# Two halves of G and V on the front ring's PSUM banks, with new instruction orders

## The chip, the cores and the metric

One core of one Trainium2 chip runs the kernel. The metric is device time in microseconds (us), taken as the median of several runs. One further execution was recorded by the hardware profiler. Its span, from the first to the last instruction, is shorter than its time by what lies around it.

## The reference

The input x is (4, 1024, 256) in fp32. Four sublayers follow each other, each as `x = x + LN(f(LN(x)))`, with a layer norm without weights on both sides of f:

```
l0 (state space):  B = x WB' + bB;  delta = softplus(x Wd' + bd);  dA = exp(A delta);  dB = (dA - 1)/(A + eps) B
                   Ct = cumprod(dA) shifted by one;  s = cumsum(dB / (Ct + eps));  Y = (Ct * Ct * s) Wo' + bo
f0 (linear):       x W' + b + (x V_r) C'
a  (attention):    softmax((x wq')(x wk')' / 4) (x wv'), transposed and reshaped, then wo'
f1 (MLP):          h = bitlinear(x, w_fc) + gate x v' fast_b' u';  bitlinear(relu(h)^2, w_proj)
```

`bitlinear` rounds its weights to -1, 0, 1 times a scale per row.

## The kernel before

The four batches are handled one after the other, but overlapped: while the back of batch b runs (attention and MLP, `a` and `f1`), the front of batch b + 1 runs beside it (`l0`, `f0`, then the normalized and transposed input of attention, and `G` and `V`). Every engine has a list of steps written out by hand for each of three phases: `*_FIRST` (weight preparation and the front of batch 0), `*_STEPS` (the body of a loop that runs three times), and `*_LAST` (the back of batch 3). A step is a name and an index, as `scores.3`. Each engine walks its own list strictly in order, and semaphores make it wait for the others. SP's list orders all DMAs: the loads of x and of the weights, the transposes (`l0_T`, `f0_T`, `a_T`, `f1_T`, `pT`) and the stores. The lists are lines 37 to 120.

The steps that the text speaks of:
- Preparation: `rank_T`, `lin`, `qk`, `o_T`, `ssm_T`, `wo_T` turn weights on TensorE, and ScalarE copies them out of PSUM. `biggest`, `big_max`, `scales` find a scale per weight matrix on VectorE. `w_hi`, `w_lo` split weights into an fp16 pair. `fc_sums`, `pr_sums`, `fc_sign`, `fc_lo`, `pr_scale`, `h_scale` prepare the rounded MLP weights, and `u_T`, `u_fast`, `u_bound` their low-rank part.
- `l0_stat`, `l0_cen`, `l0_hi`, `l0_lo`, `l0_T` normalize a pair of row tiles (index 0 to 3), split them into an fp16 pair and transpose them by DMA. `l0_proj.0` and `.1` project them into the front ring. ScalarE and VectorE then compute `abs exp ln delta cum ct dA den rden num z s w xs`, one chain over the whole sequence, and `l0_out.0` to `.3` multiply `xs` by the output weights. `ysq` and `xsq` are ScalarE's sums of squares, `res` VectorE's residual additions. `f0_out` follows in the same way, then `a_xsq`, `a_hi`, `a_lo`, `a_T`.
- `G.0`, `G.1` (x times wq'wk, half of the output features each) and `V.0`, `V.1` (the values, half of the rows each) fill 1,024 columns of PSUM each. For each, ScalarE copies the high fp16 part out, then VectorE subtracts to get the low part, and with that the place in PSUM is free.
- `scores.j` (128 queries against 1,024 keys) is followed by a row maximum on VectorE (`scores` in its list), an exponential on ScalarE, `ph` (high part, ScalarE), `pl` (low part, VectorE), the DMA transpose `pT.j`, `pv.j` on TensorE, its split (`pv` on ScalarE, then VectorE), and for each two of them `wo` and `a_ysq`, `a_res`.
- `fc.j`, its ReLU on ScalarE (`fc`), squares (`sq`, by turns ScalarE and POOL), their split (`sq_hi`, `sq_lo`), `proj.j`, and the last normalization `f1_ystat`, `f1_norm_y`, `f1_add`.

PSUM has three rings. `ps_S` has two places of two banks each, `ps_T` two of one bank, `ps_F` two of one bank. A step takes the next place of its ring in turn (`S_USE`, `T_USE`, `F_USE`, lines 361 to 364). Before, `G` and `V` all use `ps_S`, in the order `G.0 G.1 V.0 V.1 scores.0 ...`, so that `V.0` waits until VectorE has split `G.0`, and `scores.0` until it has split `V.0`. `ps_F` holds `l0_proj`, `l0_out` and `f0_out` only.

Of the kernel before, what the change touches and what calls it, by code (L numbers as in the profile page):

```python
# [31 lines left out]
def steps(text):  # L32
# [15 lines left out]
    rank_T.0 l0_hi.0 fc_sums.0 o_T.0 l0_hi.1 l0_hi.2 lin.0 l0_hi.3 ssm_T.0 w_hi.0 qk.0 A_exp.0 pr_sums.0 l0_proj.0
    l0_proj.1 abs.0 exp.0 ln.0 A_ln.0 ct.0 dA.0 w_hi.1 u_T.0 wo_T.0 u_fast.0 w_hi.2 w_hi.3 l0_ysq.0 l0_ysq.1 w_hi.4
    f0_xsq.0 f0_xsq.1 l0_ysq.2 f0_hi.0 l0_ysq.3 f0_hi.1 f0_xsq.2 f0_xsq.3 f0_hi.2 f0_hi.3 f0_ysq.0 f0_ysq.1 pr_T.0  # L50
    a_xsq.0 a_xsq.1 f0_ysq.2 a_hi.0 f0_ysq.3 a_xsq.2 a_hi.1 a_xsq.3 a_hi.2 a_hi.3 fc_T.0 pr_scales.0 fc_T.1 pr_T.1
# [1400 lines left out]
```

## Time and profile before

| | us |
|---|---|
| median of 3 runs (lowest to highest) | 545.44 (544.57 to 547.05) |
| the profiled execution's own time | 546.05 |
| its span | 544.0 |
| up to the first `G.0` | 82.91 |
| from `G.0` to `G.0` in the loop | 117.29 |

Busy shares of the span are 86% for TensorE, 73% for ScalarE, 68% for VectorE and 36% for POOL. A busy TensorE is not TensorE at its peak, since matmuls overlap and their ends are modelled. In the view of stretches the columns are the stretch, its length, and for each engine its busy time and number of instructions; then the granted TensorE clock as a share of 2.4 GHz, the busy share of the DMA engines, and the GB/s that they moved. In the timeline each row has its start, how long it lasts, the engine, the line, the operation with output and inputs, shapes and count, and in brackets how long the engine sat idle before and what ended that. Adjacent instructions of a kind are merged into one row.

### The profile page before, as it was taken

The numbers are of one execution on the slowest core, as the hardware profiler recorded it, in microseconds if no ns is written. First come the engines' busy times: TensorE is split into PE (matmuls) and PEld (weight loads), VectorE is DVE, ScalarE is ACT, GpSimd is POOL, SyncE is SP. The second block draws the span as 40 slices with busy tenths as digits, with TensorE's granted clock in tenths as the row PEclk, the third lists the DMA queues.
The fourth block names the chain that finished last, engine by engine and source line by source line (L and its number), as shares of the span: only waits on it lengthen the run. The fifth ranks groups of instructions, "written<-read, shape, count | busy, mean of one in ns | idle before, by whom it ended". The sixth has DMA issues, their size and how long they took to land.

```text
span 544.0 us, 8845 instructions
## 1 busy us (share of the span) xinstructions
PE 469.8 (86%) x2969; PEld 303.7 (56%) x2969; DVE 369.3 (68%) x743; ACT 396.8 (73%) x891; POOL 194.1 (36%) x282
## 2 busy tenths in 40 slices
...
DMA packets 138623, 46.16 MB, mean 85 GB/s; under 512 B 134653, under 2 KB 134846, under 8 KB 138334
## 3 DMA queue, kind: packets, MB, share of 16 engines
q1 hardware_dynamic: 138590, 45.80, 40.4%
...
## 4 chain that ended last, share of the span: by engine, by line
PE 33%; ACT 24%; issue 19%; DVE 16%; DMA 3%; POOL 3%; SPq 1%; POOLq 0%; DVEq 0%; ACTq 0%
PE ps_S L647 14%; PE ps_T L647 12%; ACT xn_f L878 7%; ACT pr L985 4%; DVE nmax L1277 3%; ACT r L995 3%; PE ps_F L691 3%; ACT xn_b L878 2%; ACT xn_f L890 2%; DMA xb<-in_v_o_weights 2%; DVE st_l L1175 2%; ACT pr L991 2%; DVE r L1297 1%; DVE ph L1273 1%; PE ps_F L647 1%
## 5 line engine op out<-in xcount | busy, mean ns | idle before, releaser
L647 PE MATMUL ps_T<-vv,pT 128*128 128x256 f16 x768 | 88.9, 273 | 5.9 <-DVE xb L1191 5.3
L647 PE MATMUL ps_S<-xT_a,gT 128*128 128x512 f16 x384 | 87.1, 379 | 5.4 <-ACT pr L954 5.3
L647 PE MATMUL ps_S<-xT_b,w_fc 128*128 128x512 f16 x384 | 85.8, 379 | 2.0 <-DMA xT_b<-xn_b 2.0
L647 PEld LDWEIGHTS ps_T<-vv,pT 128*128 128x128 f16 x768 | 74.9, 98 | 20.0 <-issue 7.4
L647 PEld LDWEIGHTS ps_S<-xT_a,gT 128*128 128x128 f16 x384 | 36.1, 98 | 51.2 <-ACT pr L954 10.7
L647 PEld LDWEIGHTS ps_S<-xT_b,w_fc 128*128 128x128 f16 x384 | 36.7, 98 | 46.1 <-issue 3.5
L647 PE MATMUL ps_T<-t_pr,r 128*128 128x256 f16 x512 | 57.1, 273 | 2.3 <-DVE r L1297 2.3
L954 ACT ACTIVATE pr<-ps_S,nmax,c_qk 128x1024 f32<-128x1024 f32 x32 | 38.5, 1202 | 25.5 <-DVE nmax L1280 24.8
L647 PEld LDWEIGHTS ps_T<-t_pr,r 128*128 128x128 f16 x512 | 49.9, 98 | 9.7 <-DVE r L1297 3.2
L1273 DVE TENSOR_TENSOR ph<-pr,ph 128x1024 f16<-128x1024 f32 x32 | 38.7, 1211 | 10.6 <-ACT ph L961 10.6
L1362 POOL TENSOR_TENSOR rs_f<-ms_f,half_neg 128x2 f32<-128x2 f32 x32 | 26.0, 811 | 48.0 <-ACT xn_b L878 29.0
L1297 DVE TENSOR_TENSOR r<-pr,r 128x1024 f16<-128x1024 f32 x24 | 28.8, 1224 | 18.6 <-ACT r L995 18.6
L1277 DVE TENSOR_REDUCE nmax<-ps_S 128x1 f32<-128x1024 f32 x32 | 38.9, 1214 | 2.6 <-PE ps_S L647 2.3
L961 ACT ACTIVATE ph<-pr 128x1024 f16<-128x1024 f32 x32 | 33.6, 1049 | 7.0 <-DMA pT<-ph 6.8
L1362 POOL TENSOR_TENSOR rs_ay<-ms_ay,half_neg 128x2 f32<-128x2 f32 x16 | 11.3, 707 | 73.2 <-ACT xn_b L878 73.2
L647 PE MATMUL ps_T<-w_o,on 128*128 128x256 f16 x192 | 25.3, 285 | 11.0 <-DVE on L1288 11.0
L878 ACT ACTIVATE xn_f<-ps_F,root_eps 128x256 f32<-128x256 f32 x64 | 30.2, 491 | 4.5 <-PE ps_F L647 2.3
L973 ACT ACTIVATE xn_b<-xn_b,mb_f1y,rs_f1y 128x256 f32<-128x256 f32 x32 | 17.4, 593 | 20.9 <-POOL mb_f1y L1394 20.9
L1386 POOL TENSOR_TENSOR pre<-ct,ssm_eps 128x512 f32<-128x512 f32 x4 | 4.2, 1040 | 77.8 <-ACT ct L915 77.8
L985 ACT ACTIVATE pr<-ps_S,sc_rl 128x512 f32<-128x512 f32 x48 | 31.1, 725 | 0.0
L1191 DVE SCALAR_TENSOR_TENSOR xf<-ps_F,rs_f0y,xin 128x256 f32<-128x256 f32 x32 | 14.0, 477 | 22.0 <-POOL rs_f0y L1362 22.0
L647 PEld LDWEIGHTS ps_T<-w_o,on 128*128 128x128 f16 x192 | 18.9, 102 | 17.5 <-DVE on L1288 10.5
...
## 6 DMA issues: line engine op xcount, KB each, us to landing
...
r<-in_w_fc SPq DMA_DIRECT2D x1, 1024.0 KB, 4.8
r<-in_w_proj SPq DMA_DIRECT2D x1, 1024.0 KB, 8.7
...
xT_f<-xn_f SPq DMA_TRANSPOSE x32, 3.3
pT<-ph SPq DMA_TRANSPOSE x32, 4.3
```

Source lines behind the costliest of these rows:

```text
L647: last = pe.matmul(dst, lhsT, rhs, start=(n == 0), stop=(n == len(terms) - 1))
L691: last = pe.matmul(F_bank(s)[:, t * D:(t + 1) * D], xs[:, first:first + 4 * (P - 1) + 1:4], wo_ssm[:, :], start=True, stop=True)
L878: last = act.activation(unused[:, 2 * j + n, :], i, ACT.Square, bias=bias, scale=1.0 / 16, accum_out=ms[kind][:, t:t + 1])
L954: act.activation(pr[:, j % 2, :], S_bank(s).rearrange("p a n -> p (a n)"), ACT.Exp, bias=nmax[:, j:j + 1], scale=c_qk[:, 0:1], accum_out=r ...
L961: act.activation(ph[:, j % 2, HI, :], pr[:, j % 2, :], ACT.Copy).then_inc(p_hi, 1)
L973: last = act.activation(y_b[:, t, :], y_b[:, t, :], ACT.Identity, bias=mb[:, t:t + 1], scale=rs["f1y"][:, t:t + 1])
L985: last = act.activation(rl(j)[:, i * 512:(i + 1) * 512], S_bank(s)[:, i, :], ACT.Relu, scale=sc_rl[:, f:f + 1])
L995: act.activation(hidden(HI, j), squares(j), ACT.Copy).then_inc(r2_hi, 1)
L1273: dve.tensor_tensor(ph[:, j % 2, LO, :], pr[:, j % 2, :], ph[:, j % 2, HI, :], ALU.subtract) \
L1277: dve.tensor_reduce(nmax[:, j:j + 1], S_bank(s).rearrange("p a n -> p (a n)"), AX_X, ALU.max, negate=True).then_inc(max_ready, 1)
L1297: dve.tensor_tensor(hidden(LO, j), squares(j), hidden(HI, j), ALU.subtract).then_inc(r2_ready, 1)
L1362: pool.tensor_tensor(tiles(rs[kind], kind, j), tiles(ms[kind], kind, j), half_neg[:, 0:2], ALU.pow) \
```

## The change

`G.1` and `V.1` no longer take places of `ps_S`. Each takes both banks of `ps_F` as one place, after the last `f0_out` in the ring's order. `ps_S` is left with `G.0`, `V.0`, `scores` and `fc`. In `G.1` and `V.1` each half frees its own bank, so that VectorE's split of `V.1` becomes two instructions of 512 columns. All lists of orders are replaced.

```diff
+        F_PAIR = [s for s in PE_STEPS if s in (("G", 1), ("V", 1))]
         F_USE = uses("l0_proj", "l0_out", "f0_out")
-        S_USE = {s: n for n, s in enumerate(list(uses("G", "V")) + list(uses("scores", "fc")))}
+        F_USE.update({s: len(F_USE) + 2 * n for n, s in enumerate(F_PAIR)})
+        S_USE = {s: n for n, s in enumerate([s for s in uses("G", "V") if s not in F_PAIR] +
+                                            list(uses("scores", "fc")))}
...
-        NF, NS, NT = len(F_USE), len(S_USE), len(T_USE)
+        NF, NS, NT = len(F_USE) + len(F_PAIR), len(S_USE), len(T_USE)
...
         def S_bank(s):
-            return ps_S[:, S_USE[s] % 2]
+            return ps_F[:, :, :] if s in F_PAIR else ps_S[:, S_USE[s] % 2]
+
+        def pair_full(b, s):
+
+            if s in F_PAIR:
+                return F_full, b * NF + F_USE[s] + 2
+            return S_full, b * NS + S_USE[s] + 1
...
+            def pair_wait(b, s):
+                if s in F_PAIR:
+                    ring_wait(b, F_free, NF, [F_USE[s], F_USE[s] + 1], [])
+                else:
+                    S_wait(b, s)
+
+            def pair_done(b, s):
+                if s in F_PAIR:
+                    ring_wait(b, F_free, NF, [], [F_USE[s], F_USE[s] + 1])
+                else:
+                    S_done(b, s)
...
                 if step == "V":
                     dve.wait_ge(V_hi, b * 2 + j + 1)
-                    dve.tensor_tensor(values(LO, j), S_bank(s), values(HI, j), ALU.subtract) \
-                       .then_inc(S_free[S_USE[s] % 2], 1)
+                    if s in F_PAIR:
+                        for h in range(2):
+                            lo, hi = (values(part, j)[:, h:h + 1, :] for part in (LO, HI))
+                            dve.tensor_tensor(lo, S_bank(s)[:, h:h + 1, :], hi, ALU.subtract).then_inc(F_free[h], 1)
+                    else:
+                        dve.tensor_tensor(values(LO, j), S_bank(s), values(HI, j), ALU.subtract) \
+                           .then_inc(S_free[S_USE[s] % 2], 1)
```

TensorE's `G` and `V` wait by `pair_wait` and mark each half full, `scores.0` and `pv.0` wait by `pair_done` for the splits of `G` and `V`, and ScalarE waits by `pair_full`. The first `G.0` of all now waits for both of the last two preparation copies.

The orders that the prediction speaks of, whole or from the step on that matters:

```diff
 PE_FIRST
-    rank_T.0 o_T.0 lin.0 qk.0 ssm_T.0 l0_proj.0 big_T.0 l0_proj.1 big_all.0 u_T.0 u_fast.0 wo_T.0 l0_out.0 l0_out.1
-    l0_out.2 l0_out.3 u_bound.0 pr_T.0 f0_out.0 f0_out.1 f0_out.2 f0_out.3 pr_scales.0 fc_T.0 fc_T.1 pr_T.1 G.0 G.1
+    rank_T.0 qk.0 lin.0 ssm_T.0 o_T.0 wo_T.0 l0_proj.0 l0_proj.1 big_T.0 big_all.0 u_T.0 u_fast.0 u_bound.0 l0_out.0
+    l0_out.1 pr_T.0 l0_out.2 l0_out.3 f0_out.0 f0_out.1 pr_scales.0 f0_out.2 f0_out.3 fc_T.0 pr_T.1 fc_T.1 G.0 G.1
 PE_STEPS
-    scores.0 scores.1 scores.2 scores.3 scores.4 pv.0 l0_proj.0 scores.5 l0_proj.1 pv.1 pv.2 scores.6 wo.0 scores.7
-    pv.3 pv.4 wo.1 l0_out.0 pv.5 l0_out.1 l0_out.2 wo.2 pv.6 l0_out.3 pv.7 fc.0 wo.3 f0_out.0 fc.1 fc.2 f0_out.1
+    scores.0 scores.1 scores.2 scores.3 scores.4 pv.0 l0_proj.0 l0_proj.1 scores.5 pv.1 scores.6 wo.0 pv.2 scores.7
+    pv.3 pv.4 wo.1 l0_out.0 l0_out.1 pv.5 l0_out.2 wo.2 pv.6 l0_out.3 pv.7 f0_out.0 wo.3 fc.0 fc.1 f0_out.1 fc.2
 ACT_STEPS
-    scores.0 ph.0 scores.1 l0_hi.0 l0_hi.1 ph.1 scores.2 ph.2 l0_hi.2 l0_hi.3 scores.3 l0_proj.0 scores.4 pv.0 ph.3
-    l0_proj.1 abs.0 exp.0 pv.1 ln.0 ph.4 pv.2 scores.5 ct.0 ph.5 dA.0 a_ysq.0 pv.3 scores.6 f1_xsq.0 ph.6 scores.7
+    scores.0 ph.0 l0_hi.0 scores.1 l0_hi.1 scores.2 l0_hi.2 l0_hi.3 ph.1 ph.2 scores.3 pv.0 l0_proj.0 scores.4
+    l0_proj.1 ph.3 abs.0 exp.0 ln.0 pv.1 ph.4 ct.0 scores.5 a_ysq.0 dA.0 ph.5 pv.2 scores.6 f1_xsq.0 pv.3 ph.6
...
-    f1_norm_y.0 G.0 f1_norm_y.1 G.1 f1_norm_y.2 V.0 V.1 f1_norm_y.3
+    f1_norm_y.0 G.0 G.1 f1_norm_y.1 f1_norm_y.2 V.0 V.1 f1_norm_y.3
 DVE_FIRST
-    l0_lo.1 l0_lo.2 l0_lo.3 w_lo.0 biggest.0 u_gate.0 big_max.0 scales.0 rows.0 delta.0 A_coef.0 cum.0 v_max.0
-    l0_proj.0 l0_proj.1 pr_scale.0 rden.0 num.0 z.0 s.0 w.0 xs.0 pr_sign.0 l0_res.0 l0_res.1 w_lo.1 f0_lo.0 l0_res.2
...
-    a_lo.2 a_lo.3 w_lo.2 fc_lo.0 w_lo.3 G.0 G.1 w_lo.4 V.0 fc_lo.1 V.1
+    l0_lo.2 l0_lo.3 fc_scale.0 w_lo.0 biggest.0 big_max.0 u_gate.0 pr_scale.0 l0_proj.0 scales.0 l0_proj.1 delta.0
+    A_coef.0 cum.0 rows.0 rden.0 num.0 z.0 s.0 w.0 xs.0 pr_sign.0 l0_res.0 l0_res.1 w_lo.1 f0_lo.0 u_bound.0 f0_lo.1
...
+    a_lo.3 w_lo.3 fc_lo.0 G.0 G.1 w_lo.4 fc_lo.1 h_scale.0 V.0 V.1
 DVE_STEPS
-    l0_stat.0 scores.0 l0_stat.1 scores.1 l0_stat.2 pl.0 scores.2 l0_stat.3 l0_lo.0 l0_lo.1 pl.1 scores.3 l0_lo.2
-    l0_lo.3 pl.2 scores.4 rinv.0 pl.3 rinv.1 l0_proj.0 pv.0 scores.5 rinv.2 l0_proj.1 pv.1 delta.0 rinv.3 rinv.4
-    cum.0 pl.4 pv.2 scores.6 rden.0 num.0 a_res.0 z.0 pl.5 s.0 scores.7 w.0 pv.3 xs.0 pv.4 pl.6 a_res.1 rinv.5
+    l0_stat.0 l0_stat.1 scores.0 l0_stat.2 scores.1 l0_stat.3 pl.0 scores.2 l0_lo.0 l0_lo.1 scores.3 l0_lo.2 l0_lo.3
+    rinv.0 rinv.1 pl.1 pl.2 scores.4 rinv.2 rinv.3 l0_proj.0 l0_proj.1 pv.0 rinv.4 scores.5 pl.3 delta.0 pv.1 cum.0
+    pl.4 scores.6 rden.0 a_res.0 num.0 pv.2 z.0 pl.5 s.0 pv.3 w.0 rinv.5 xs.0 scores.7 pv.4 pl.6 rinv.6 l0_res.0
 SP_FIRST
-    w_fc.0 x.0 w_lin.0 w_pr.0 w_vo.0 w_low.0 w_ssm.0 w_qk.0 w_rows.0 l0_T.0 l0_T.1 l0_T.2 l0_T.3 f0_T.0 f0_T.1
+    x.0 w_ssm.0 w_lin.0 w_low.0 w_qk.0 w_rows.0 w_vo.0 w_fc.0 w_pr.0 l0_T.0 l0_T.1 l0_T.2 l0_T.3 f0_T.0 f0_T.1
 SP_STEPS
-    pT.0 l0_T.0 l0_T.1 pT.1 l0_T.2 l0_T.3 pT.2 pT.3 pT.4 pT.5 pT.6 pT.7 f1_T.0 f1_T.1 f0_T.0 f1_T.2 f0_T.1 f0_T.2
-    f1_T.3 f0_T.3 load.0 a_T.0 a_T.1 a_T.2 a_T.3 store.0 store.1
+    pT.0 l0_T.0 l0_T.1 l0_T.2 l0_T.3 pT.1 pT.2 pT.3 pT.4 pT.5 pT.6 pT.7 f0_T.0 f1_T.0 f1_T.1 f0_T.1 f1_T.2 f0_T.2
+    f0_T.3 f1_T.3 a_T.0 load.0 a_T.1 a_T.2 a_T.3 store.0 store.1
 DVE_LAST
-    scores.0 rinv.0 scores.1 pl.0 scores.2 scores.3 rinv.1 pl.1 pl.2 scores.4 pv.0 rinv.2 rinv.3 pl.3 pv.1 scores.5
-    pv.2 pl.4 scores.6 a_res.0 pl.5 pv.3 scores.7 rinv.4 pl.6 pv.4 rinv.5 pl.7 a_res.1 rinv.6 pv.5 f1_lo.0 a_res.2
+    scores.0 scores.1 rinv.0 pl.0 scores.2 pl.1 scores.3 scores.4 pl.2 pv.0 rinv.1 rinv.2 pv.1 pl.3 scores.5 rinv.3
+    a_res.0 pl.4 scores.6 pl.5 pv.2 f1_lo.0 scores.7 rinv.4 pv.3 pl.6 rinv.5 rinv.6 pv.4 pl.7 a_res.1 pv.5 a_res.2
```

## Rows read from the trace of the kernel before

**Rows 1.** The page, its first part: busy us, share of the span, instructions.
```profile
PE 469.8 (86%) x2969; PEld 303.7 (56%) x2969; DVE 369.3 (68%) x743; ACT 396.8 (73%) x891; POOL 194.1 (36%) x282
```

**Rows 2.** Stretches: preparation, its `l0_out`, and two parts of a turn.
```profile
29.00:47.70 18.70, 6.23 (x16) 1.60 (x14) 17.97 (x36) 10.42 (x15) 6.84 (x4) 0.57 0.00 0
47.70:61.20 13.50, 12.26 (x29) 6.94 (x30) 8.84 (x16) 11.24 (x39) 4.86 (x7) 0.50 0.12 23
...
214.30:264.50 50.20, 42.51 (x260) 25.75 (x259) 41.96 (x76) 35.73 (x62) 12.94 (x16) 0.97 0.49 95
264.50:312.40 47.90, 47.23 (x319) 32.25 (x317) 29.57 (x55) 47.82 (x131) 23.07 (x25) 1.00 0.39 79
```

**Rows 3.** The page, DMA issues: count, KB each, us from issue to landing.
```profile
r<-in_w_fc SPq DMA_DIRECT2D x1, 1024.0 KB, 4.8
```

**Rows 4.** Timeline of the opening: start, us, engine, line, operation, wait before.
```profile
0.72 0.40 SPq L482 DMA_DIRECT2D r<-in_w_fc  x1
...
6.80 0.75 DVE L1175 BATCH_NORM_STATS2 st_l<-xin 128x6 f32<-128x256 f32 x2 [3.86 <-DMA xin<-in_L_attn_x]
...
13.07 3.78 PE L574 MATMUL ps_S<-less_mean,xb 128*128 128x256 f32 x8 [2.09 <-DMA xb<-in_v_o_weights]
...
27.02 1.46 PE L647 MATMUL ps_F<-xT_f,w_ssm 128*128 128x512 f16 x6
...
46.21 1.38 DVE L1253 TENSOR_TENSOR xs<-ct,delta 64x512 f32<-64x512 f32 x2
...
47.69 3.77 PE L691 MATMUL ps_F<-wo_ssm,xs 65*128 65x256 f32 x8 [2.33 <-DVE xs L1253]
...
56.38 3.78 PE L596 MATMUL ps_S<-vv,ones_b 16*128 16x512 f32 x4
...
61.17 1.44 PE L647 MATMUL ps_F<-w_lin,xT_f 128*128 128x256 f16 x6
...
79.64 1.32 SPq L494 DMA_TRANSPOSE xT_a<-xn_f  x1
...
82.91 6.94 PE L647 MATMUL ps_S<-xT_a,m_qk 128*128 128x512 f16 x24 [2.45 <-DMA xT_a<-xn_f]
```

**Rows 5.** Timeline of a turn, from `G.0` to the logarithm.
```profile
203.76 5.34 PE L647 MATMUL ps_S<-xT_a,m_qk 128*128 128x512 f16 x24
...
209.01 5.14 PEld L647 LDWEIGHTS ps_S<-w_v,xT_a 128*128 128x128 f16 x48 [0.40 <-DVE gT L1264]
...
217.61 1.19 DVE L1277 TENSOR_REDUCE nmax<-ps_S 128x1 f32<-128x1024 f32 x1
...
230.06 2.70 SPq L501 DMA_TRANSPOSE pT<-ph  x1
...
237.65 1.46 PE L647 MATMUL ps_F<-xT_f,w_ssm 128*128 128x512 f16 x6 [1.19 <-DMA xT_f<-xn_f]
...
243.55 0.63 ACT L905 ACTIVATE ab<-ab 128x512 f32<-128x512 f32 x1
```

**Rows 6.** Timeline of the same turn, from `cum` to the next `G.0`.
```profile
244.96 1.21 DVE L1226 TENSOR_TENSOR_SCAN cum<-ones_n,delta 128x512 f32<-128x512 f32 x1
...
246.80 1.21 ACT L954 ACTIVATE pr<-ps_S,nmax,c_qk 128x1024 f32<-128x1024 f32 x1
...
260.62 1.37 DVE L1253 TENSOR_TENSOR xs<-ct,delta 64x512 f32<-64x512 f32 x2
...
260.76 2.74 PE L647 MATMUL ps_T<-w_o,on 128*128 128x256 f16 x12 [2.74 <-DVE on L1288]
...
264.58 0.47 ACT L878 ACTIVATE xn_f<-ps_F,root_eps 128x256 f32<-128x256 f32 x1
...
314.05 7.16 PE L647 MATMUL ps_T<-t_pr,r 128*128 128x256 f16 x64 [0.77 <-DVE r L1297]
...
321.05 5.34 PE L647 MATMUL ps_S<-xT_a,m_qk 128*128 128x512 f16 x24
```

**Rows 7.** Timeline of the last part, its last `wo`.
```profile
498.49 1.47 PE L647 MATMUL ps_T<-w_o,on 128*128 128x256 f16 x12 [1.23 <-DVE on L1288]
```

More of the change, by code:

```diff
@@ L46 @@
+    f0_out.2 fc.3 fc.4 f0_out.3 fc.5 fc.6 fc.7 proj.0 proj.1 proj.2 proj.3 G.0 G.1 V.0 V.1
 """)
 ACT_FIRST = steps("""
[L48 to L51, printed above, removed]
@@ L52 @@
-    G.0 G.1 V.0 V.1
+    A_exp.0 l0_hi.0 rank_T.0 l0_hi.1 qk.0 l0_hi.2 l0_hi.3 ssm_T.0 lin.0 fc_sums.0 w_hi.0 o_T.0 pr_sums.0 l0_proj.0
+    l0_proj.1 abs.0 exp.0 ln.0 A_ln.0 w_hi.1 wo_T.0 u_T.0 ct.0 dA.0 u_fast.0 w_hi.2 l0_ysq.0 l0_ysq.1 f0_xsq.0
+    pr_T.0 f0_hi.0 f0_xsq.1 l0_ysq.2 f0_hi.1 l0_ysq.3 f0_xsq.2 f0_xsq.3 f0_hi.2 f0_hi.3 f0_ysq.0 f0_ysq.1
+    pr_scales.0 a_xsq.0 a_xsq.1 f0_ysq.2 f0_ysq.3 a_hi.0 a_xsq.2 a_hi.1 a_xsq.3 a_hi.2 a_hi.3 w_hi.3 pr_T.1 fc_T.0
+    w_hi.4 G.0 G.1 fc_T.1 V.0 V.1
@@ L60 @@
-    sq.4 sq_hi.3 sq_hi.4 sq_hi.5 fc.6 f0_ysq.3 fc.7 sq.6 a_xsq.2 sq_hi.6 sq_hi.7 a_hi.1 a_xsq.3 a_hi.2 a_hi.3
-    f1_norm_y.0 G.0 f1_norm_y.1 G.1 f1_norm_y.2 V.0 V.1 f1_norm_y.3
+    scores.0 ph.0 l0_hi.0 scores.1 l0_hi.1 scores.2 l0_hi.2 l0_hi.3 ph.1 ph.2 scores.3 pv.0 l0_proj.0 scores.4
+    l0_proj.1 ph.3 abs.0 exp.0 ln.0 pv.1 ph.4 ct.0 scores.5 a_ysq.0 dA.0 ph.5 pv.2 scores.6 f1_xsq.0 pv.3 ph.6
+    f1_hi.0 pv.4 a_ysq.1 l0_ysq.0 scores.7 l0_ysq.1 ph.7 pv.5 f0_xsq.0 f1_xsq.1 l0_ysq.2 a_ysq.2 f0_hi.0 f0_xsq.1
@@ L62 @@
+    f1_hi.1 f0_xsq.2 pv.6 l0_ysq.3 f1_xsq.2 f0_hi.1 pv.7 f1_hi.2 f0_xsq.3 f0_ysq.0 a_ysq.3 f0_hi.2 f0_hi.3 fc.0
+    f1_xsq.3 sq.0 f1_hi.3 f0_ysq.1 a_xsq.0 fc.1 sq_hi.0 a_hi.0 fc.2 f0_ysq.2 sq_hi.1 sq.2 fc.3 sq_hi.2 fc.4 a_xsq.1
+    sq_hi.3 fc.5 sq.4 f0_ysq.3 sq_hi.4 fc.6 sq_hi.5 fc.7 sq.6 a_xsq.2 sq_hi.6 sq_hi.7 a_hi.1 a_xsq.3 a_hi.2 a_hi.3
+    f1_norm_y.0 G.0 G.1 f1_norm_y.1 f1_norm_y.2 V.0 V.1 f1_norm_y.3
 """)
 DVE_FIRST = steps("""
-    l0_stat.0 l0_cen.0 l0_stat.1 l0_stat.2 l0_stat.3 l0_lo.0 l0_cen.1 l0_cen.2 l0_cen.3 ssm_norm.0 fc_scale.0
```

82 lines of the change are left out of this document (44 added, 38 removed).

## The prediction

> **What bounds the kernel now.** I read three views in this order. First the page's busy shares: TensorE is busy 86% of the span and ScalarE 73% [rows 1], so neither alone bounds everything. Then the busy time in stretches [rows 2]. It shows four regimes. In the preparation, from 29.0 to 47.7, TensorE is busy 6.23 of 18.70 us and VectorE 17.97: one chain through VectorE sets the time. In the loop's first part (214.3 to 264.5) no engine is full: TensorE 42.51 and ScalarE 35.73 of 50.20. In its second part (264.5 to 312.4) ScalarE is busy 47.82 of 47.90 us: whatever lead or lag ScalarE has at 264.5 is carried to 312.4. After that, `proj`, `G` and `V` run on TensorE. Last the timeline, for where the waits sit [rows 4 to 7]. Three turns of 117.3 us (`G.0` starts at 203.76 and at 321.05 [rows 5, 6]), an opening of 82.91 us up to the first `G.0` [rows 4], and a last part make up the 544.0 us.
>
> The profiled execution took 546.05 us, 2.05 more than its span and 0.6 more than the median of 545.44. I sum against 546.05 and take 0.6 off at the end.
>
> **The change, term by term.** A new order has no row, so I carried each engine's new list forward, step by step, with the durations of the same instructions in the trace of before, and compare with the rows at a few places.
>
> *Opening.* Before, `w_fc` is first in SP's list (issued 0.72, landed 4.8 later [rows 3, 4]) and VectorE waits 3.86 us for x, until 6.80 [rows 4]. With x first, its two halves are 1 MB like `w_fc`, so the second lands about 5.5 and the first about 4.2: the statistics start some 2.6 us earlier. Behind them the weights now come in the order in which TensorE uses them, and the 3.78 us of `o_T`, which started only when its load had landed at 13.07 [rows 4], no longer stand ahead of `lin` and `qk`. Carried forward, `l0_proj.1` ends at 24.6 instead of 28.5 (27.02 + 1.46 [rows 4]). Of these 3.9 us VectorE eats 1.7: `biggest`, `big_max`, `pr_scale` and `scales` now stand ahead of `delta`. So `xs` ends at about 45.4 instead of 47.6 [rows 4], 2.2 earlier. Next, `u_bound`: its 3.78 us at 56.38 stand between `l0_out.3` and `f0_out.0` (61.17) [rows 4]; now it runs before `l0_out.0`, in the stretch where TensorE idles two thirds of the time [rows 2], and costs nothing there. What is then late for `f0_out.0` is the transpose of `f0_lo.0`, which I put at 57.4, so 3.8 ahead. ScalarE's list of squares behind it keeps 2.9 of that, and `fc_sign` (eight VectorE instructions) still delays `f0_res.2`. The last `a_T`, issued at 79.64 before [rows 4], comes at about 75.8 and `G.0` at 79.1 instead of 82.91. Three leftovers (`w_lo.4`, `fc_lo.1`, `h_scale`) now stand ahead of `V.0` on VectorE and take 0.4 back. Term: -3.4 us, between -1.5 (only the weight order helps and the list behind eats the rest) and -5.
>
> *The PSUM places.* `V.0` no longer shares a place with `G.0`; the wait this ends was 0.40 us on the weight load [rows 5], once per stage. The new waits: `G.1` needs both front banks, which `f0_res.3` freed long before, in the middle of `proj`; `V.1` needs `G.1`'s split on VectorE, which by ScalarE's new list (`G.0 G.1` together, `f1_norm_y.1` behind) ends 0.2 before `V.1`'s turn. Behind a late `V.1` stand all of `scores`, and each microsecond it is late counts fully; 0.2 us is thin cover. The split of `V.1` into two 512-wide instructions, each a second issue on VectorE, I bound by 0 and one such instruction's 0.7 us, and take 0.1, since the two 512-wide halves of `G`'s split overlap in their rows. The next `l0_proj.0` waits for them too, 16 us later: nothing. Term: -0.3 per stage, and I count it inside the loop's term.
>
> *The loop.* I count t from the first matmul of `G.0` (203.76 before [rows 5]).
> Loss first: `l0_stat.1` now precedes the first row maximum: 0.95 us, so `nmax.0` starts at t 14.9 instead of 13.9 (217.61 [rows 5]), and the first four exponentials are about 1 us late.
> Gain: `pl.1` and `pT.1` no longer stand ahead of `l0_lo.2` and `l0_T.2`. Before, SP was busy issuing `pT.1` for 2.70 us at 230.06 and `l0_proj.1` waited 1.19 us for its transpose until 237.65, t 33.9 [rows 5]. Now the two transposes go out at t 25.8 and 27.1 and `l0_proj.1` can run at t 30.4, right behind `l0_proj.0`. The logarithm ends at t 37.3 instead of 40.4 (243.55 + 0.63 [rows 5]), `cum` at 39.7 instead of 42.4 (244.96 + 1.21 [rows 6]), and `xs` at 54.4 instead of 58.2 (260.62 + 1.37 [rows 6]).
> Gain: `wo.1`'s idle 2.74 us, which ended with VectorE's `pv.3` at 260.76 [rows 6], shrinks, since `pv.3` now stands directly behind `s`, and `scores.7` behind `xs`. `wo.1` starts at t 53.0 instead of 57.0.
> Together ScalarE has, at t 60.2, done what before it did only 3.6 us later (`l0_ysq.0` alone started at 264.58, t 60.8 [rows 6]; now `l0_ysq.0`, `l0_ysq.1`, `f1_hi.0` and `pv.5` are behind it). ScalarE stays full from there in my list, so the lead lasts until new waits eat it: `sq_hi.1` and `sq_hi.7` wait for POOL's squares, `fc.5` for TensorE. I end `sq_lo.7` at t 107.8, after which `proj.2`, which waited 0.77 us for it until 314.05, t 110.3 [rows 6], starts at 107.9. The 7.16 us of `proj.2` and `.3` [rows 6] bring `G.0` to t 115.0 instead of 117.3; the last `a_T` lands at 114.7 and is just hidden. Term: -2.3 per turn, three turns: -6.9; from 0 (the lead is eaten wholly) to -3.6 per turn.
>
> *The last part.* In its new list `f1_lo.0` and `pl.7` come about 1 us sooner, and `wo.3`, which waited 1.23 us for VectorE until 498.49 [rows 7], starts about 0.8 sooner; `fc` and `proj` behind it are TensorE alone. Term: -0.8, from +0.5 to -1.5.
>
> Sum: -3.4 - 6.9 - 0.8 = -11.1; 546.05 - 11.1 = 534.95, and 0.6 less for the median: **534.3 us**.
>
> **A rule weighed.** In the preparation the granted clock was 0.57 and then, although TensorE was busy 12.26 of 13.50 us, 0.50 (1.2 GHz) until 61.2 [rows 2]. The Trainium skill (TensorE: Matmul & The Clock Gate, Part 1: The HAM clock gate) says that the array runs at half clock when it has idled and goes back to full after a busy spell. By that rule `u_fast` and `u_bound`, moved ahead of `l0_out`, might bring 2.4 GHz back for it. The trace of before does not bear it out: one busy stretch stayed at 0.50.
>
> **The rivals.**
> A. *The clock comes back early.* `l0_out.0` to `.1` took 3.77 us at 1.2 GHz [rows 4]; at 2.4 half of that, 1.9 less, and `f0_out.0` gains a little too: 2 us more in the opening, 532.3. For it: two more busy matmul steps in the idle stretch. Against: [rows 2] as above.
> B. *The loop's lead is given back.* ScalarE and TensorE are both full in the second part (47.82 and 47.23 of 47.90 us [rows 2]), so a lead can be lost in any mutual wait, and the a_T transpose sits only 0.3 us under the path. Then only opening and end remain: 545.44 - 4.2 = 541.2. Against: the lists of the second part hold the same work, and my list shows few waits.
> C. *Slower: `ct.0` holds up the exponentials.* ScalarE now has `ct.0` ahead of `scores.5`; before, `scores.5` came first (246.80, t 43.0 [rows 6]). If `cum` is no earlier than before (t 42.4), `ct` with its copy and its table load (2.4 us) pushes `scores.5` to t 44.8 or later, and with it `scores.7` on TensorE, `pv.3`, `wo.1`: +1.8 per turn, and the +1 of `l0_stat.1` on top, 2.8 x 3 = 8.4; with -4.2 outside the loop 549.6. It decides at `cum` ending after t 40.6. I have it at 39.7, so 0.9 us of cover.
> D. *Nothing visible.* Opening and loop each gain under 1.5 us: 543.5. That needs both of my chains wrong.
>
> **How the numbers follow.** Forecast 0.58, A 0.10, B 0.16, C 0.08, D 0.08. The forecast's own range, by the bounds of its terms, is 529 to 539. Low end 528: opening -5, loop -3.6 x 3, end -1.5 gives 528.1. High end 543: it takes in B and most of D and leaves out C and a little at the low side. Within 0.5% (542.7 to 548.2) is about what a measurement here cannot tell from no change. Faster: forecast, A, most of B and none of D, 0.82; same: D and the rest, 0.10; slower: C, 0.08.
>
> **What would show it.** In the changed trace: x's first statistics near 4.2; `l0_proj.1` ending near 24.6; `u_bound` before `l0_out.0`; `G.0` near 79; per turn `l0_proj.1` without a wait for its transpose, `xs` near t 54, ScalarE full from t 55 on, and 115 us from `G.0` to `G.0`. Wrong would be: a wait of `V.1` for VectorE, `scores.5` on ScalarE waiting behind `ct.0`, `G.0` waiting for `a_T`, or idle ScalarE after t 60.

## The result and the profile after

The changed kernel takes 528.56 us (median of 4 runs, 527.70 to 532.05) against 545.01 for the kernel before on the same chip (4 runs, 543.77 to 547.05): a ratio of 0.9707, 95% interval 0.9653 to 0.976. That is 16.5 us less; the forecast was 11.1 less, 534.3, with a range of 528 to 543. The profiled execution took 528.16, 2.06 more than its span.

The page after, first busy time, then the granted clock in 40 slices:
```profile
PE 462.8 (88%) x2969; PEld 302.3 (57%) x2969; DVE 370.9 (70%) x747; ACT 395.2 (75%) x891; POOL 194.1 (37%) x282
...
PEclk9965669999999999999999999999999999999998
```
The work is the same as in [rows 1]; the span around it is 17.9 us shorter. Between the two ends the clock has no dent in this execution.

Where the time went shows in the turns, counted from `G.0` to `G.0`. After, in the view of stretches, the three turns and the last part:
```profile
78.44:193.87 115.43, 107.88 (x717) 71.85 (x718) 86.72 (x168) 91.08 (x207) 37.38 (x49) 0.99 0.49 91
193.87:307.10 113.23, 106.57 (x718) 71.54 (x716) 85.89 (x167) 93.06 (x213) 45.84 (x67) 1.00 0.45 93
307.10:420.27 113.17, 106.58 (x719) 71.60 (x716) 85.88 (x167) 93.09 (x213) 45.85 (x67) 1.00 0.42 84
420.27:526.10 105.83, 93.32 (x634) 60.90 (x631) 54.55 (x101) 65.67 (x121) 32.42 (x54) 0.98 0.33 70
```
Before, the second and third turn in the same view:
```profile
203.76:321.05 117.29, 108.16 (x719) 71.68 (x717) 84.93 (x166) 93.42 (x213) 46.48 (x67) 0.99 0.44 90
321.05:437.14 116.09, 106.90 (x719) 71.05 (x717) 84.94 (x166) 93.45 (x213) 46.50 (x67) 1.00 0.41 82
```
Before, the first turn took 120.85 (82.91 to 203.76) and the last part 106.86. So the 17.9 us of the two spans are -4.47 up to `G.0`, -5.42, -4.06 and -2.92 in the turns, and -1.03 at the end. The two turns of before do the same work in the same order, yet differ by 1.20: the second has a clock of 0.99, the third of 1.00. The prediction's base of 117.29 was the disturbed one. Against the third turn, the changed loop gains 2.9 per turn.

The opening after, in the timeline:
```profile
3.97 0.75 DVE L1201 BATCH_NORM_STATS2 st_l<-xin 128x6 f32<-128x256 f32 x2 [1.04 <-DMA xin<-in_L_attn_x]
22.35 2.75 PE L650 MATMUL ps_F<-xT_f,w_ssm 128*128 128x512 f16 x12 [1.08 <-DVE w_ssm L1160]
38.25 3.75 PE L605 MATMUL ps_S<-vv,ones_b 16*128 16x512 f32 x4 [2.25 <-ACT vv L862]
43.48 1.38 DVE L1279 TENSOR_TENSOR xs<-ct,delta 64x512 f32<-64x512 f32 x2
44.97 3.77 PE L706 MATMUL ps_F<-wo_ssm,xs 65*128 65x256 f32 x8 [2.97 <-issue]
57.16 1.46 PE L650 MATMUL ps_F<-w_lin,xT_f 128*128 128x256 f16 x6 [3.43 <-DVE xin L1217]
78.44 4.10 PE L650 MATMUL ps_S<-xT_a,m_qk 128*128 128x512 f16 x12 [2.95 <-DMA xT_a<-xn_f]
```
Against [rows 4]: the statistics start 2.83 earlier, `xs` ends 2.73 earlier, `u_bound` (38.25) stands in idle time, and `G.0` comes 4.47 earlier, still waiting for the transpose.

A turn after, in the timeline:
```profile
193.87 2.75 PE L650 MATMUL ps_S<-xT_a,m_qk 128*128 128x512 f16 x12
208.74 1.19 DVE L1311 TENSOR_REDUCE nmax<-ps_S 128x1 f32<-128x1024 f32 x1
224.86 1.46 PE L650 MATMUL ps_F<-xT_f,w_ssm 128*128 128x512 f16 x6 [0.87 <-DMA xT_f<-xn_f]
230.91 0.63 ACT L931 ACTIVATE ab<-ab 128x512 f32<-128x512 f32 x1
232.57 1.22 DVE L1252 TENSOR_TENSOR_SCAN cum<-ones_n,delta 128x512 f32<-128x512 f32 x1
246.69 1.39 DVE L1279 TENSOR_TENSOR xs<-ct,delta 64x512 f32<-64x512 f32 x2
246.75 1.47 PE L650 MATMUL ps_T<-w_o,on 128*128 128x256 f16 x12
249.49 0.47 ACT L904 ACTIVATE xn_f<-ps_F,root_eps 128x256 f32<-128x256 f32 x1 [0.21 <-PE ps_F L706]
300.11 7.16 PE L650 MATMUL ps_T<-t_pr,r 128*128 128x256 f16 x64 [1.09 <-DVE r L1331]
307.10 2.75 PE L650 MATMUL ps_S<-xT_a,m_qk 128*128 128x512 f16 x12
```
Subtract 193.87 for t: first maximum 14.9, `l0_proj.1` 31.0, logarithm done 37.7, `cum` done 39.9, `xs` done 54.2, `wo.1` 52.9, `l0_ysq.0` 55.6, `proj.2` 106.2, next `G.0` 113.2. The same turn in two stretches, cut at `l0_ysq.0`:
```profile
193.87:249.40 55.53, 51.67 (x331) 32.39 (x329) 45.47 (x88) 39.57 (x71) 19.27 (x34) 1.00 0.46 95
249.40:298.40 49.00, 47.29 (x321) 32.58 (x320) 32.44 (x57) 48.91 (x130) 23.37 (x25) 1.00 0.43 91
```
ScalarE is busy 48.91 of 49.00 us in the second: it has no wait there, and what it gained before t 55 reaches the end.

### The profile page after: what moved, and what is told of

The parts are those of the page before. It is cut to its first block, busy times and chain, and to the rows that moved or that the text cites. A ratio compares the mean times of both kernels' runs of the same rounds, so it can differ in the third digit from the quotient of the medians.

```text
span 526.1 us, 8850 instructions
## 1 busy us (share of the span) xinstructions
PE 462.8 (88%) x2969; PEld 302.3 (57%) x2969; DVE 370.9 (70%) x747; ACT 395.2 (75%) x891; POOL 194.1 (37%) x282
## 4 chain that ended last, share of the span: by engine, by line
PE 37%; ACT 26%; issue 20%; DVE 7%; POOL 6%; DMA 2%; POOLq 0%; SPq 0%; ACTq 0%; DVEq 0%
PE ps_T L650 17%; PE ps_S L650 11%; ACT xn_f L904 8%; PE ps_F L650 5%; ACT pr L1011 4%; ACT r L1021 3%; ACT xn_f L916 3%; POOL xin L1405 2%; DVE r L1331 2%; ACT xn_b L904 2%; POOL rs_l L1390 2%; ACT pr L1017 2%; ACT rl_more L1011 1%; DMA lin_w<-in_lin_weights 1%; ACT xn_b L916 1%
## 5 line engine op out<-in xcount | busy, mean ns | idle before, releaser
L650 PEld LDWEIGHTS ps_S<-xT_a,gT 128*128 128x128 f16 x384 | 36.6, 98 | 52.1 <-ACT pr L980 12.4
L650 PEld LDWEIGHTS ps_S<-xT_b,w_fc 128*128 128x128 f16 x384 | 37.3, 98 | 43.0 <-ACT pr L1011 0.8
L650 PE MATMUL ps_T<-t_pr,r 128*128 128x256 f16 x512 | 57.1, 273 | 3.3 <-DVE r L1331 3.3
L1331 DVE TENSOR_TENSOR r<-pr,r 128x1024 f16<-128x1024 f32 x24 | 31.6, 1332 | 18.1 <-ACT r L1021 18.1
L1433 POOL TENSOR_TENSOR pr<-pr 128x1024 f32<-128x1024 f32 x12 | 23.1, 1922 | 23.5 <-ACT pr L1011 23.5
L650 PE MATMUL ps_F<-w_lin,xT_f 128*128 128x256 f16 x192 | 26.7, 281 | 4.8 <-DVE xin L1217 3.4
L650 PE MATMUL ps_T<-w_o,on 128*128 128x256 f16 x192 | 23.6, 273 | 5.4 <-DVE on L1322 5.4
```

The source lines that it names most:

```text
L650: last = pe.matmul(dst, lhsT, rhs, start=(n == 0), stop=(n == len(terms) - 1))
L1331: dve.tensor_tensor(hidden(LO, j), squares(j), hidden(HI, j), ALU.subtract).then_inc(r2_ready, 1)
L1433: pool.tensor_tensor(rl(j), rl(j), rl(j), ALU.mult) \
```

## The experiments

### Orders and places apart

The first four kernels split the change: the first phase's lists alone, the lists of loop and last part alone, all lists with the old rings, and the new rings with all old lists.

```diff
 opening_only   kernel before, PE/ACT/DVE/POOL/SP_FIRST of the new kernel
 body_only      kernel before, *_STEPS and *_LAST of the new kernel
 orders_only    kernel before, all lists of the new kernel
 ring_only      new kernel, all lists of the kernel before
```


> The kernel before with only the five lists of the first phase (weights, front of batch 0) replaced by the new ones; old PSUM rings, old loop, old last part. Theory (the gain is in the orders, and is larger than forecast in the opening too): the first G.0 starts at 78.4 as in the changed kernel, 4.5 earlier than before, and the first turn keeps about 1 us more of the new opening; the loop behind it is the old one, with turns of 116 to 117 us, and TensorE's clock falls to its lower level at wo.1 in one or two turns as before. 545.0 - 5.6 = 539.4, clearly under 541. Rival (the opening is worth the forecast 3.4 and the excess of the gain comes from the loop): 541.6.

> The kernel before with only the lists of the loop and of the last part replaced; old opening, old PSUM rings. Theory (orders alone, ScalarE's lead is kept to the end of a turn): second and third turn 113.2 us as in the changed kernel, first about 116.5 since the old opening stands ahead of it, last part 105.8; no fall of the clock at wo.1, whose wait is gone. 545.0 - 12.3 = 532.7. Rival (the orders give the forecast -2.3 per turn and the rest of the loop's gain is that of the new PSUM places): 545.0 - 6.9 - 0.8 = 537.3.

> All new lists, but the old PSUM rings: G.0, G.1, V.0, V.1 all in ps_S. Theory (the places are worth nothing, since scores.0 starts 10.50 after G.0 in the kernel before and 10.55 after it in the changed one): 528.5, within 0.7 of the changed kernel. Rival (the places carry the excess): V.0 waits for the split of G.0 again, 0.40 us in each of four stages, and what hangs on it: 530.2 or more.

> The new PSUM places with all the old lists. Theory (places worth nothing): 545.0, within 1. Rival (places give a gain of their own, 0.4 us per stage or more): 543.4 or less. Third possibility: slower, since in ScalarE's old list f1_norm_y.1 stands between G.0 and G.1, and V.1 now waits for G.1's split: up to +0.3 per stage, 546.2.

Measured, with 546.19 for the kernel before: opening_only 542.09 (ratio 0.9942, 0.9904 to 0.998), body_only 532.76 (0.9753, 0.9719 to 0.9788), orders_only 530.86 (0.9716, 0.9685 to 0.9747), ring_only 544.92 (0.9992, 0.9961 to 1.0024).

The medians of opening_only and orders_only fit the rivals' numbers rather than the theory's, but the traces say why. opening_only's `G.0` starts at 78.14, as the theory has it; its ten runs lie in two groups, 540.2 to 540.7 and 545.4 to 545.9, with one between. The mean granted clock of a run is 0.952 to 0.955 in the first group and 0.943 to 0.946 in the second, and the trace, one of the first, has a clock of 1.00 in every turn behind the first. The theory's extra microsecond in the first turn is not there (121.16, 2 more than in fill_wo1 below): the clock is at 0.50 until t 5.9, in fill_wo1 until about t 2.5. orders_only has a first turn of 118.75, with this stretch in it, behind a wait of 2.15 us ahead of `l0_proj.1`:
```profile
114.00:118.00 4.00, 4.00 (x13) 1.43 (x11) 1.36 (x3) 3.37 (x5) 0.00 (x0) 0.57 0.73 137
118.00:122.00 4.00, 4.00 (x32) 2.96 (x31) 3.18 (x5) 2.11 (x4) 0.00 (x0) 1.00 0.00 0
```
The clock (third number from the end) fell to its lower level there. Its other turns are the test of the places:
```profile
196.82:309.90 113.08, 106.70 (x718) 71.43 (x716) 85.81 (x166) 93.16 (x213) 47.94 (x67) 1.00 0.45 93
309.90:422.91 113.01, 106.70 (x718) 71.38 (x716) 85.82 (x166) 93.05 (x213) 45.74 (x67) 1.00 0.42 84
```
and ring_only's, with old lists:
```profile
203.84:319.96 116.12, 106.99 (x719) 71.22 (x716) 84.90 (x167) 93.31 (x213) 46.46 (x67) 1.00 0.44 91
319.96:436.08 116.12, 107.03 (x718) 71.14 (x716) 84.91 (x167) 93.31 (x213) 46.46 (x67) 1.00 0.41 82
```
New lists give 113.0 to 113.1 with the old rings and 113.2 with the new; old lists 116.1 with either. body_only, with the old rings and the old opening, has turns of 115.44, 113.01 and 113.11 and a last part of 105.99, where the changed kernel has 115.43, 113.23, 113.17 and 105.83. The places bring nothing, perhaps 0.1 to 0.2 us of loss per turn. The loop's gain is the lists'.

### The clock ahead of `wo.1`

In the kernel before, the granted clock around `wo.1` of the second turn:
```profile
251.00:255.00 4.00, 2.54 (x24) 2.03 (x21) 4.00 (x4) 2.15 (x6) 0.70 (x1) 1.00 0.00 1
255.00:259.00 4.00, 2.79 (x24) 2.27 (x24) 3.94 (x6) 2.16 (x7) 1.08 (x1) 1.00 0.26 49
259.00:263.00 4.00, 2.24 (x11) 1.64 (x12) 3.92 (x8) 2.61 (x4) 0.00 (x0) 0.66 0.44 82
```
TensorE is busy about two thirds of 8 us, idles 2.74, and the clock falls to 1.2 GHz: `wo.1` took 2.74 there [rows 6], against 1.47 for the same twelve matmuls in [rows 7]. In the third turn the same wait was followed by 1.48, at full clock:
```profile
378.03 1.48 PE L647 MATMUL ps_T<-w_o,on 128*128 128x256 f16 x12 [2.74 <-DVE on L1288]
```
Two kernels take this apart: one covers the wait with work that means nothing, one ends it.

```diff
 fill_wo1: kernel before, TensorE, loop only
                 if step == "wo":
+                    if j == 1 and not isinstance(b, int):
+                        F_wait(b + 1, ("l0_out", 0))
+                        for _ in range(8):
+                            pe.matmul(F_bank(("l0_out", 0)), m_qk[:, HI, 0, 0:P], ...)
 pv3_only: kernel before, DVE_STEPS
-    ... z.0 pl.5 s.0 scores.7 w.0 pv.3 xs.0 pv.4 ...
+    ... z.0 pl.5 s.0 pv.3 scores.7 w.0 xs.0 pv.4 ...
```


> The kernel before with one addition in the loop: ahead of wo.1, TensorE runs eight extra matmuls of 128x512 on constant weights into a free place of the front ring (1.7 us at 2.4 GHz, in the 2.74 us in which it idles there). Nothing waits for them; the order is the old one. Theory (part of the kernel before's time, and its spread, is TensorE's clock falling to 1.2 GHz in the gap ahead of wo.1, in some turns of some executions): wo.1 takes 1.47 us in every turn, no stretch of a turn after G.0 has a clock under 1, turns 116.1, and the median goes to the low end of the kernel before, about 543.8 against 546, with less spread. Rival (the fall is not from that gap): wo.1 still takes 1.9 to 2.7 us in some turn, same median, same spread.

> The kernel before with one step of VectorE's loop list moved: pv.3 directly behind s, ahead of scores.7 and w. Theory (the 2.74 us wait of wo.1 is the visible end of VectorE's one chain up to xs, so that ending the wait alone brings nothing): wo.1 starts 2 us earlier, but l0_out.0 behind it waits for xs as before; undisturbed turns stay at 116.1, up to +0.4 for the exponential behind scores.7; median 545 to 546, less if the clock falls no more. Rival (the wait of wo.1 is itself on the path, as the forecast took it): turns of 114.

Measured, with 546.18 before: fill_wo1 542.05 (0.9933, 0.9895 to 0.997; six runs, 541.39 to 544.09, against 544.18 to 550.61), pv3_only 543.46 (0.9967, 0.9938 to 0.9996). In fill_wo1's trace the eight matmuls and `wo.1` behind them:
```profile
254.69 1.89 PE L751 MATMUL ps_F<-m_qk 128*128 128x512 f16 x8
257.60 1.48 PE L647 MATMUL ps_T<-w_o,on 128*128 128x256 f16 x12 [1.02 <-DVE on L1293]
```
`wo.1` starts at t 57.1, no earlier than before, and the turns are 116.2 and 116.0; but no turn behind `G.0` has a lowered clock. 24 useless matmuls make the kernel 4.1 us faster (1.6 to 5.7 by the interval, which takes in the 3.0 by which its three turns are shorter than those of before). pv3_only is the other half:
```profile
373.40 1.48 PE L647 MATMUL ps_T<-w_o,on 128*128 128x256 f16 x12 [0.70 <-DVE on L1288]
376.85 1.30 PE L691 MATMUL ps_F<-wo_ssm,xs 65*128 65x256 f32 x4 [1.97 <-DVE xs L1253]
```
`wo.1` runs 2 us earlier, and the next step waits 1.97 for `xs` instead: turns of 116.25 and 116.27. In the old lists the wait itself was worth nothing; what hung on it was the clock. Theory held in both, rivals fell.

TensorE's wait for `xs` is not the only one left. ScalarE's last wait of over 0.3 us ahead of `proj.2` is at the exponential of `scores.7` (`exp.7`):
```profile
374.75 1.21 ACT L954 ACTIVATE pr<-ps_S,nmax,c_qk 128x1024 f32<-128x1024 f32 x1 [2.91 <-DVE nmax L1280]
```
It waits for VectorE's `scores.7` until t 56.35; in the third turn of before until t 55.90. The new lists move `scores.7` behind `xs` on VectorE and `exp.7` behind `l0_ysq.0` on ScalarE. There ScalarE waits for `wo.1` instead, 0.83 us until t 54.4. So with the new lists the start of `wo.1` is on ScalarE's path, beside `xs`. No run moves `pv.3` back there.

### What makes the loop's lead

```diff
 pT1_first: changed kernel, three moves taken back
 SP_STEPS    -l0_T.0 l0_T.1 l0_T.2 l0_T.3 pT.1         +l0_T.0 l0_T.1 pT.1 l0_T.2 l0_T.3
 DVE_STEPS   -scores.3 l0_lo.2 l0_lo.3 rinv.0 rinv.1 pl.1   +scores.3 pl.1 l0_lo.2 l0_lo.3 rinv.0 rinv.1
 ACT_STEPS   -l0_hi.1 scores.2 l0_hi.2 l0_hi.3 ph.1    +l0_hi.1 ph.1 scores.2 l0_hi.2 l0_hi.3
 T_first: kernel before, the same moves alone
 SP_STEPS    -l0_T.1 pT.1 l0_T.2 l0_T.3                +l0_T.1 l0_T.2 l0_T.3 pT.1
 DVE_STEPS   -pl.1 scores.3 l0_lo.2 l0_lo.3            +scores.3 l0_lo.2 l0_lo.3 pl.1
 ACT_STEPS   -ph.1 scores.2 ph.2 l0_hi.2 l0_hi.3       +scores.2 l0_hi.2 l0_hi.3 ph.1 ph.2
 ct_after: changed kernel, ACT_STEPS
             -ph.4 ct.0 scores.5                       +ph.4 scores.5 ct.0
```


> The changed kernel with one thing of the old order back in the loop: the transpose pT.1 ahead of l0_T.2 on SP, with its pl.1 ahead of l0_lo.2 on VectorE and its ph.1 ahead of scores.2 on ScalarE. Theory (the lead begins with the two transposes of l0 going out first, and runs through l0_proj.1, ln, cum, xs and ScalarE's full second part to the next G.0): l0_proj.1 waits for its transpose again and ends at t 35 instead of 32.4, xs at t 57 instead of 54.2, the turn takes 115.5 to 116 instead of 113.2: 528.6 + 7.5 = 536, between 534.5 and 537.5. Rival (the gain sits in other moves, above all the ones behind cum): 531 or less.

> The kernel before with one thing of the new loop order: the two transposes l0_T.2 and l0_T.3 go out ahead of pT.1 on SP; for that pl.1 moves behind l0_lo.3 on VectorE and ph.1, ph.2 behind l0_hi.3 on ScalarE. All else old. Theory (this is the move that makes the loop's gain; taking it back cost 2.7 us in a turn): undisturbed turns of 113.5 to 114.2 instead of 116.1, l0_proj.1 ending at t 32 to 33 instead of 35.3, xs at t 55 to 56 instead of 58.2; median 538 to 540. Rival (it needs the new lists around it, as the old TensorE list has scores.5 between l0_proj.0 and l0_proj.1): turns of 115.5 or more, 544.

> The changed kernel with scores.5 back ahead of ct.0 in ScalarE's loop list, the pair of rival C. Theory (VectorE's chain from cum to xs sets the first part, and the exponential has slack): the exponential starts 2 to 3 us earlier and TensorE's 1.8 us wait for a place in ps_S goes, but ct and xs come 0.4 to 1 later and the turn is 0.3 to 0.8 longer, 113.5 to 114; median 529.5 to 531. Rival (the wait that ends is on the path): turns of 112.5, 526.5.

pT1_first took 541.14 (0.9899, 0.9865 to 0.9934), more than any of the theories said. Its turns are 121.81, 117.40 and 115.90. The third, at full clock, is the theory's, 2.7 longer than after, with `l0_proj.1` ending at t 35.2 and `xs` at 56.9. The others are longer, with falls of the clock. The second of these rows, of the second turn, and the fourth, of the third, are `l0_proj.1`:
```profile
229.90 1.46 PE L650 MATMUL ps_F<-xT_f,w_ssm 128*128 128x512 f16 x6
234.85 2.72 PE L650 MATMUL ps_F<-xT_f,w_ssm 128*128 128x512 f16 x6 [3.50 <-DMA xT_f<-xn_f]
...
347.30 1.46 PE L650 MATMUL ps_F<-xT_f,w_ssm 128*128 128x512 f16 x6
352.12 1.46 PE L650 MATMUL ps_F<-xT_f,w_ssm 128*128 128x512 f16 x6 [3.37 <-DMA xT_f<-xn_f]
```
So the order of two transposes, with the moves of `pl.1` and `ph.1` that go with it, is worth 2.7 us of a turn in its chain, and more again where the clock falls behind the wait that it leaves.

T_first took 542.72 against 545.94 (0.9933, 0.9913 to 0.9953); its turn at full clock is 115.21, between theory and rival: the move alone brings 0.9 of the 2.9. `l0_proj.1` ends at t 34.0 and `xs` at 57.4, both later than the theory had them. ScalarE's timeline shows two waits, for `pT` and for `scores.7`:
```profile
236.02 1.06 ACT L961 ACTIVATE ph<-pr 128x1024 f16<-128x1024 f32 x1 [1.19 <-DMA pT<-ph]
237.11 0.77 ACT L894 ACTIVATE pre<-ps_F,ssm_w,m_ssm 64x512 f32<-64x512 f32 x1
...
257.14 1.20 ACT L954 ACTIVATE pr<-ps_S,nmax,c_qk 128x1024 f32<-128x1024 f32 x1 [1.98 <-DVE nmax L1280]
```
In ScalarE's old list `ph.3` precedes the copy of `l0_proj.1`, and it now waits for the later `pT.1`; on TensorE `scores.5` precedes `l0_proj.1`. `exp.7` starts at t 55.0 instead of 55.9, as much earlier as the turn is shorter. The new lists move all three away. That the move needs these companions is read from this trace; they were not run one by one.

ct_after took 532.81 (0.9752, 0.9708 to 0.9797). Its turns at full clock are 113.77 and 113.70, so 0.55 longer, as the theory said, although the exponential of `scores.5` started 1.8 earlier (t 40.4 instead of 42.2): `xs` ends 0.55 later, at t 54.7. The median is above the theory's since the first turn, 119.52, had a fall of the clock too. The pair that rival C feared is right as the change has it.

### The opening

```diff
 loads_only: kernel before, SP_FIRST of the new kernel
 warm: changed kernel, extra matmuls of 128x512 behind u_T (20), u_fast (10), u_bound (18), l0_out.3 (10),
       ahead of the first G.0 (12, into its own place, once that is free)
 after_fill: changed kernel, 7 such matmuls ahead of the first G.0 (into the front ring),
       3 ahead of l0_proj.1's wait in the loop
```


> The kernel before with only SP's first list new: x first, then the weights in the order of their use, w_fc and w_pr last. To be read from the trace up to the first G.0. Theory (x first is what starts the opening's chain sooner, but TensorE's and VectorE's old lists still hold it up): statistics of x at 4.0, l0_proj.1 ending at 26 to 27 instead of 28.5, xs at 46.0 to 46.8 instead of 47.6, G.0 at 80.5 to 82 instead of 82.9. Rival (the loads alone carry the opening): G.0 at 78.4 to 79.5. Third (w_fc and w_pr late hold up the scales and signs): later than 82.9.

> The changed kernel with TensorE kept busy in the first phase: extra matmuls of 128x512 on resident operands into PSUM that is free, 20 behind u_T, 10 behind u_fast, 18 behind u_bound, 10 behind l0_out.3 and 12 ahead of the first G.0, each 0.22 us at 2.4 GHz, all in stretches in which it idles. Theory (rival A of the prediction: at half clock TensorE's work in the opening is on the path): no stretch at 0.50 between 30 and 61, l0_out.0 and .1 in 1.9 instead of 3.77 us, the first 12 matmuls of G.0 in 2.75 instead of 4.10, G.0 about 1.5 earlier; 528.6 - 3 = 525.6. Rival (VectorE and ScalarE set the opening, the clock costs only where G.0 itself runs): -1.4, 527.2. Third: the extra matmuls don't hold the clock up, or stand in the way of u_fast or l0_out: 528.6 or more.

> The changed kernel with extra matmuls of 128x512 on resident weights that nothing waits for: 7 ahead of the first G.0, in the 2.95 us in which TensorE waits for the last transpose, and in the loop 3 ahead of l0_proj.1's wait (0.87 us). Theory (the clock, not the order, is what is left to gain there): G.0 starts at 78.4 as before but runs at 2.4 GHz nearly from the start (its 12 matmuls in 2.75 to 3.2 us instead of 4.10), the first turn is 114.1 to 114.5 instead of 115.4, and executions with a fall of the clock in the loop become rarer: median 527, 1 to 1.5 below the changed kernel, and less spread. Rival (no cover, the extra matmuls stand in the way or raise no clock): 528.6 or more.

loads_only (one run, 544.92) has `G.0` at 82.25. With the old first lists `G.0` starts between 81.48 and 83.55 in six traces, so this is no gain that can be told. (With the new first lists and no extra matmuls it is 77.58 to 79.16, in five.) The statistics start 2.74 earlier and `xs` 0.17:
```profile
4.06 0.75 DVE L1175 BATCH_NORM_STATS2 st_l<-xin 128x6 f32<-128x256 f32 x2 [1.12 <-DMA xin<-in_L_attn_x]
...
46.04 1.38 DVE L1253 TENSOR_TENSOR xs<-ct,delta 64x512 f32<-64x512 f32 x2
```
Both theories expected more: loading x first shows no gain while the lists behind it are the old ones.

warm took 533.34 (0.9792, 0.9744 to 0.984), slower than the changed kernel. It did raise the clock, in these stretches to 0.98, 1.00 and 1.00 where the changed kernel has 0.50, 0.50 and 0.61:
```profile
38.00:44.00 6.00, 6.00 (x23) 2.35 (x22) 5.83 (x7) 0.32 (x1) 4.14 (x2) 0.98 0.00 0
44.00:50.00 6.00, 3.85 (x20) 2.91 (x19) 5.10 (x8) 2.38 (x10) 1.41 (x2) 1.00 0.00 0
...
56.00:62.00 6.00, 4.30 (x36) 3.56 (x36) 3.90 (x10) 5.17 (x20) 2.29 (x4) 1.00 0.23 44
```
`l0_out.0` and `.1` took 2.21 instead of 3.77, and yet:
```profile
57.03 0.83 PE L656 MATMUL ps_F<-w_lin,xT_f 128*128 128x256 f16 x6 [1.35 <-DVE xin L1229]
```
`f0_out.0` starts at 57.03 instead of 57.16, 11.6 us behind the start of `l0_out.0` instead of 12.2. The chain there is VectorE's, ScalarE's and the transposes'; rival A's mechanism happened, and up to `f0_out.0` its price was 0.1 to 0.6 us, not 2. Behind that the clock fell again, to 0.50 from 66 to 68, where the changed kernel has 1.00: the six matmuls of an `f0_out` took 1.49 instead of 0.82, and the first `a_T` was issued at 72.65 instead of 71.04. So what a full clock through all of `f0_out` is worth stays open. Most of the loss is the extra work itself: the last twelve matmuls could only start at 79.32 and held `G.0` up to 83.56. after_fill fills the wait ahead of `G.0` in another way:
```profile
74.95 3.19 PE L649 MATMUL ps_F<-m_qk 128*128 128x512 f16 x7
77.93 3.49 PE L655 MATMUL ps_S<-xT_a,m_qk 128*128 128x512 f16 x12
```
`G.0`'s first twelve matmuls run in 3.49 instead of 4.10 and the first turn is 115.01 instead of 115.43, but the median of six runs, 529.21 (0.9699, 0.967 to 0.9728), can't be told from the changed kernel's. No kernel here beats the changed one by more than these runs can tell.

## Why the prediction was right, and where its sizes were off

**Right: the first half of a turn.** But for one, each step forecast there is in the trace within 0.4 us: first maximum t 14.9 as forecast, logarithm 37.7 (37.3), `cum` 39.9 (39.7), `xs` 54.2 (54.4), `wo.1` 52.9 (53.0), ScalarE's t 60.2 at 59.9. Only `l0_proj.1` came 0.6 late (31.0 for 30.4), since it kept a wait of 0.87. That the transposes start it was tested by pT1_first; T_first shows that in the old lists they bring 0.9 of the 2.9.

**Off: the second half.** The step that failed is the lead "eaten" by waits of `sq_hi.1` and `sq_hi.7` for POOL and of `fc.5` for TensorE. I put the end of `sq_lo.7` at t 107.8; it is 106.2, and ScalarE had none of these waits. With `proj.2` at 106.2 instead of 107.9, `G.0` came at 113.2 instead of 115.0.

**Off: the base.** `wo.1` took 2.74 in [rows 6] and 1.47 in [rows 7], twelve matmuls each. The prediction rested on both rows and did not compare them. It took all three turns as 117.3; they were 120.85, 117.29 and 116.09. The turn of 117.29 held 1.2 us of lowered clock, and the first turn some 1.7 (fill_wo1 and pv3_only, with no fall behind `G.0`, have 119.0 and 119.2). In the profiled execution of the changed kernel the wait is gone and so are these: some 2.9 of the 17.9 us. In the old lists `wo.1`'s shorter wait as such was worth nothing (pv3_only); in the new ones ScalarE waits for `wo.1`, and what its earlier start brings there was not priced.

**Off: the loop's sum.** -6.9 was forecast and -12.4 came: 2.9 by the clock, 9.5 by the lists (3.7, 2.9 and 2.9, the first against the 119.1 just named). That is outside the term's own bound of -3.6 x 3 = -10.8; without the clock it is inside. The -0.3 per stage for the PSUM places, counted inside it, was 0: the 0.40 us of `V.0` in [rows 5] went, but `scores.0` starts at t 10.55 against 10.50.

**Luck in the range.** 528.56 lies 0.6 above the low end of 528. The 529 to 539 that the prediction calls its bounds does not follow from them: they add up to 528.1 and 544.4. The loop went beyond its bound, by a clock that the prediction did not count there, and the range held since opening and last part stayed inside theirs.

**Opening and last part.** `xs` ended at 44.9 (forecast 45.4), `f0_out.0` started at 57.2 (57.4), `G.0` at 78.4 (79.1): -4.5 against -3.8, and the 0.4 that I took back for leftovers ahead of `V.0` did not show. Five traces with these first lists have `G.0` between 77.58 and 79.16, so the 0.7 is no more than they differ by. The 2.9 that the prediction lets ScalarE's squares keep does not fit its own 3.8 at `G.0`. What the prediction put first, x loaded first, shows no gain by itself (loads_only). The last part gained 1.03 (0.8).

**The rivals.** A did not come; forced, it brought 0.1 to 0.6 up to `f0_out.0` (warm), and the part behind stays open. B fell: the lead is kept whole. C did not come, as `cum` ended before its point of decision, and its order is the better one (ct_after). D fell.

**Left open.** Why the clock falls in one turn and not in the next behind the same wait of 2.74 us, and so what it costs the kernel before on average. That it falls there, and that in the profiled execution with extra work it did not, was shown; the rest was not tried. The changed kernel is not free of falls either: its slowest run, 532.05, has a mean granted clock of 0.949 against 0.954 to 0.957 in the other three, and ct_after lost clock behind a wait of 2.52 us in its first turn. The medians of kernels that differ by 1 to 4 us hold some of this chance.
